# One decoder layer on one core: narrower waits of the cross attention's query projections, one meeting of the engines per stage end, semaphores cleared later, output stores awaited behind the join of the two expert paths

## The edit

The query projections of the half `b = 1` wait for two query pieces only; the key projection behind them waits for the third. The two attentions and the routing no longer clear their semaphores and meet again at their end: their semaphores go to a list `used`, which GpSimd clears at the start of its program in the next attention, while the others already work. What the self attention and the routing use is cleared by nobody. The routed expert path runs without a `Block`, and the wait for the output stores stands behind the join of the two paths.

```diff
-def phase_semaphores(nc, phase):
+def phase_semaphores(nc, phase, used=None):
     held = []
     def end():
+        if used is not None:
+            used.extend(held)
+            return
         nc.clear_and_free_semaphores(held)
         nc.all_engine_barrier()
...
+def clear_used(nc, used):
+    if used:
+        nc.clear_and_free_semaphores(list(used))
+        used.clear()
...
     # attention
     with ExitStack() as st:
-        sem = phase_semaphores(nc, st)
+        ended = list(used)
+        used.clear()
+        sem = phase_semaphores(nc, st, used)
...
     # attention, GpSimd's program, ahead of its first instruction
+            clear_used(nc, ended)
             if causal:
                 pool.sem_inc(rope_added, ROTATED)
...
     # attention, TensorE's program
                     if kind == "proj":
-                        if b == 1 and i == 0:
+                        if b == 1 and causal and i == 0:
+                            pe.wait_ge(wp_done, (kv + 1) * NWP + WP0)
+                        elif b == 1 and not causal and i == 0:
+                            pe.wait_ge(wp_done, kv * NWP + WP0 + WQ // 512)
+                        elif b == 1 and not causal and i == groups:
                             pe.wait_ge(wp_done, (kv + 1) * NWP + WP0)
                         project(h + 1, 1 - b, i, job, psJ[BANK[b][k]], jobs_back(h, k, last))
...
     # phase_ssm and phase_route
-        sem = phase_semaphores(nc, st)
+        sem = phase_semaphores(nc, st, used)
...
     # phase_moe_routed
-        named = phase_semaphores(nc, st)
+        taken = []
+        st.callback(lambda: [nc.release_semaphore(held) for held in taken])
+        def named(name):
+            taken.append(nc.alloc_semaphore(name=name))
+            return taken[-1]
...
-        block = st.enter_context(nc.Block())
-        @block.sync
-        def _(sp):
+        def sync_program(sp):
...
-                sp.dma_start(out[...], X[:, i, :]).then_inc(out_done, 16)
-            sp.wait_ge(out_done, 16 * NT)
+                sp.dma_start(out[...], X[:, i, :]).then_inc(out_landed, 16)
...
+        sync_program(nc.sync)
+        gpsimd_program(nc.gpsimd)
+        tensor_program(nc.tensor)
+        scalar_program(nc.scalar)
+        vector_program(nc.vector)
...
     # decoder_layer, behind If / Else
+        nc.sync.wait_ge(out_landed, 16 * NT)
```

More of the change, by code:

```diff
@@ L100, in split_banks, with phase_ssm @@
     return pe_job, act_job, dve_job, lo_done
-def phase_ssm(nc, X, XT, CT, x, ctxt, mask, W_in, W_out, log_A, W_dt, b_dt, consts, rope_in, weights, fetch, spare, wide, first, clear):
+def phase_ssm(nc, used, X, XT, CT, x, ctxt, mask, W_in, W_out, log_A, W_dt, b_dt, consts, rope_in, weights, fetch, spare, wide, first, clear):
     identF, causal, maskb, flag, ropeC, ropeS, zeros = consts
@@ L558, in phase_norm @@
 def phase_norm(nc, name, X, identF, XT=None, norm_w=None, layer=True, out=None, keep=None,
-               rows=None, fetch=(), landed=()):
+               rows=None, fetch=(), landed=(), out_landed=None):
     with ExitStack() as st:
@@ L587, in phase_norm @@
         kept = s("kept")
-        ms_done, me_done, rr_done, xw_done, out_done = (
-            s("ms_done"), s("me_done"), s("rr_done"), s("xw_done"), s("out_done"))
+        ms_done, me_done, rr_done, xw_done = s("ms_done"), s("me_done"), s("rr_done"), s("xw_done")
         rms = norm_w is not None
@@ L619, in _ @@
                     sp.wait_ge(ln_done, i + 1)
-                    sp.dma_start(out[i // TPB, (i % TPB) * P:(i % TPB + 1) * P, :], X[:, i, :]).then_inc(out_done, 16)
-                sp.wait_ge(out_done, 16 * NT)
+                    sp.dma_start(out[i // TPB, (i % TPB) * P:(i % TPB + 1) * P, :], X[:, i, :]).then_inc(out_landed, 16)
+                sp.wait_ge(out_landed, 16 * NT)
         @block.gpsimd
@@ L711, in head_loads, with attention @@
              Wv[:, bass.ds(kv * HD, HD)].rearrange("(k p) c -> p k c", p=P))]
-def attention(nc, name, X, XT, KVT, identF, weights, Wq, Wk, Wv, Wo, kv_heads, groups, keys, mask_of, flag, rope, ready=False, tail=None,
+def attention(nc, used, name, X, XT, KVT, identF, weights, Wq, Wk, Wv, Wo, kv_heads, groups, keys, mask_of, flag, rope, ready=False, tail=None,
               wo_raw=None, turned=None, route=None, banks=None, carried=None):
@@ L1814, in w13_split_pieces, with phase_route @@
     return [(W13[:, :, :, k, c:c + F // 2], W13raw[:, :, k, c:c + F // 2]) for c in (0, F // 2) for k in range(DC)]
-def phase_route(nc, W13raw, W13, W2raw, w2_load, arrived, lg, top, idx, p12, onehot, rank, row1, first_at,
+def phase_route(nc, used, W13raw, W13, W2raw, w2_load, arrived, lg, top, idx, p12, onehot, rank, row1, first_at,
                 expert, row_of, counts, over):
     with ExitStack() as st:
-        named = phase_semaphores(nc, st)
+        named = phase_semaphores(nc, st, used)
         sem = lambda n: named(f"route_{n}")
@@ L1943, in phase_moe_routed @@
 def phase_moe_routed(nc, X, X2, XT, XW, XPF, XP, XG, YG, identF, w1, w3, w2, W13raw, W13, W2raw, W2, p12, onehot,
-                     rank, row1, first_at, expert, row_of, counts, arrived, spare, out):
+                     rank, row1, first_at, expert, row_of, counts, arrived, spare, out, out_landed):
     with ExitStack() as st:
-        named = phase_semaphores(nc, st)
+        taken = []
[3 more added lines that the diff above has]
+            return taken[-1]
         sem = lambda n: named(f"rmoe_{n}")
@@ L2020, in phase_moe_routed @@
         combined, added = sem("combined"), sem("added")
-        half_done, stats_done, mv_done, ve_done, rstd_done, ln_done, out_done = (
-            sem("half_done"), sem("stats_done"), sem("mv_done"), sem("ve_done"), sem("rstd_done"), sem("ln_done"),
-            sem("out_done"))
+        half_done, stats_done, mv_done, ve_done, rstd_done, ln_done = (
+            sem("half_done"), sem("stats_done"), sem("mv_done"), sem("ve_done"), sem("rstd_done"), sem("ln_done"))
         w13_pieces = w13_split_pieces(W13, W13raw)
@@ L2111, in _, with gpsimd_program @@
                 sp.wait_ge(ln_done, i + 1)
[L2112 to L2116, removed]
+                sp.dma_start(out[i // TPB, (i % TPB) * P:(i % TPB + 1) * P, :], X[:, i, :]).then_inc(out_landed, 16)
+        def gpsimd_program(pool):
             pool.wait_ge(slots_done, 1)
@@ L2148, in _, with tensor_program @@
                 nc.gpsimd.tensor_tensor(shift[:, i:i + 1], negm[:, i:i + 1], rstd[:, i:i + 1], ALU.mult).then_inc(shift_done, 1)
-        @block.tensor
-        def _(pe):
+        def tensor_program(pe):
             def step(p, first, last_e):
@@ L2216, in _, with scalar_program @@
             over_experts(pe, step)
-        @block.scalar
-        def _(act):
+        def scalar_program(act):
             def rows_high():
@@ L2267, in _, with vector_program @@
                                      scale=rstd[:, i:i + 1]).then_inc(ln_done, 1)
-        @block.vector
-        def _(dve):
+        def vector_program(dve):
             def rows_low():
@@ L2586, in decoder_layer @@
         zeroed, kept = nc.alloc_semaphore(name="zeroed"), nc.alloc_semaphore(name="kept")
+        out_landed = nc.alloc_semaphore(name="out_landed")
+        used = []
         xg = XG.rearrange("(n p r) d -> n p r d", p=P, r=2)
@@ L2622, in decoder_layer @@
             weights, loads = attention_weights(nc, cross, "xa", 2, DCTX // P, xWq, xWk, xWv)
-            phase_ssm(nc, X, XT, CT, x, ctxt, mask, W_in, W_out, log_A, W_dt, b_dt,
+            phase_ssm(nc, used, X, XT, CT, x, ctxt, mask, W_in, W_out, log_A, W_dt, b_dt,
                       (identF, causal, maskb, flag, ropeC, ropeS, zeros), rope_in, weights, loads, X2, wide, first, cleared)
@@ L2626, in decoder_layer @@
                      [both.enter_context(nc.psum_tensor(f"att_psJ{i}", [P, 512], F32)) for i in range(3)])
-            attention(nc, "xa", X, XT, CT, identF, weights, xWq, xWk, xWv, xWo, 8, 2, S2,
+            attention(nc, used, "xa", X, XT, CT, identF, weights, xWq, xWk, xWv, xWo, 8, 2, S2,
                       lambda b, t: maskb[:, b, :], flag, None, ready=True, turned=wide,
@@ L2630, in decoder_layer @@
                             ((ropeC, ropeS), carried, 4)), banks=banks)
-        attention(nc, "sa", X, XT, XT, identF, (own_raw, own_split, own_in), wq, wk, wv, wo, 4, 4, S,
+        attention(nc, used, "sa", X, XT, XT, identF, (own_raw, own_split, own_in), wq, wk, wv, wo, 4, 4, S,
                   lambda b, t: causal[:, S - (t + 1) * P:S], None, (ropeC, ropeS), ready=True, wo_raw=own_wo,
@@ L2646, in decoder_layer @@
         over = sb("over", [P, 1], I32)
-        phase_route(nc, W13raw, W13, W2raw, (W2raw[:], w2[0].rearrange("(k p) d -> p k d", p=P), arrived[1]), arrived, lg,
+        phase_route(nc, used, W13raw, W13, W2raw, (W2raw[:], w2[0].rearrange("(k p) d -> p k d", p=P), arrived[1]), arrived, lg,
                     top, idx, p12, onehot, rank, row1, first_at, expert, row_of, counts, over)
```

(5 more changed lines are left out.)

## What the kernel has to compute

```python
x = layernorm(x + ssm(x))                    # W_in, decay per channel, scan over tokens, W_out
# cross attention: 16 query heads, 8 key/value heads, head width 128
q, k, v = x @ Wq, ctx @ Wk, ctx @ Wv         # 512 -> 2048, 256 -> 1024, 256 -> 1024
x = layernorm(x + softmax(q @ k.T / sqrt(128)) @ v @ Wo)
# feed-forward block: causal self attention with rotary positions, then experts
h = x + self_attention(rmsnorm(x) * norm1_w) # 16 query heads, 4 key/value heads
y = h + moe(rmsnorm(h) * norm2_w)            # 8 experts, the best 2 of each token, hidden width 1024
out = layernorm(x + y)
```

## The kernel as it stood

| | |
|---|---|
| measured time, median of 3 runs | 1399.34 us |
| time of the profiled execution | 1399.79 us |
| its span | 1398.2 us |
| PE busy | 1308.2 us (94%) |
| DVE busy | 1025.2 us (73%) |
| ACT busy | 809.7 us (58%) |
| POOL busy | 372.2 us (27%) |
| stretch 80 to 640 us (cross attention): PE, DVE, ACT busy | 543.95, 406.49, 351.64 of 560 us |
| the same stretch: granted TensorE clock | 1.00 of full speed |

### One profiled run, no edit

How to read it: one execution, slowest core, us unless ns; L and a number is a source line. 1 busy time by engine, 2 the same in 40 slices (tenths; PEclk the granted TensorE clock), 3 DMA queues, 4 the chain that set the end, 5 groups by cost and what they waited for, 6 DMA issues and landing times. The chain is left out here.

```text
span 1398.2 us, 24596 instructions
## 1 busy us (share of the span) xinstructions
PE 1308.2 (94%) x7941; PEld 714.1 (51%) x7941; DVE 1025.2 (73%) x1966; ACT 809.7 (58%) x1464; POOL 372.2 (27%) x605
## 2 busy tenths in 40 slices
PE   7988999999999999998897999999878999999993
PEld 4444444444444444443344555555445556666771
DVE  5847777777777777777788888898778655566676
ACT  5537566666666666666547666665754444345552
POOL 5402010111101020201367565564346000000025
PEclk9999999999999999999999999999988999999997
DMA  8618576767575757668434453535575865677653
GB/s 257 176 66 158 112 153 112 151 111 152 106 156 105 154 108 158 120 147 158 100 118 76 75 140 71 133 73 101 105 190 199 265 188 176 220 238 241 226 153 120
DMA packets 447644, 205.13 MB, mean 147 GB/s; under 512 B 396864, under 2 KB 411200, under 8 KB 447552
## 3 DMA queue, kind: packets, MB, share of 16 engines
q1 hardware_dynamic: 444416, 195.62, 59.1%
q0 software_dynamic: 2560, 8.39, 1.8%
q10 hardware_dynamic: 576, 0.00, 0.0%
HBM read 87.38 MB, written 16.45 MB: 74 GB/s over the span
## 5 line engine op out<-in xcount | busy, mean ns | idle before, releaser
L1619 DVE SCALAR_TENSOR_TENSOR X<-xa_SC,xa_rs,X 128x1024 f16<-128x1024 f32 x128 | 164.3, 1283 | 98.6 <-issue 97.9
L1419 ACT ACTIVATE X<-xa_SC,xa_rs 128x1024 f16<-128x1024 f32 x128 | 147.1, 1149 | 110.3 <-POOL xa_rs L1066 110.3
L1273 PE MATMUL xa_psS<-xa_KT,xa_QT 128*128 128x512 f16 x768 | 186.4, 379 | 6.0 <-DVE xa_mn L1661 4.6
L1285 PE MATMUL att_psO<-wide,xa_V 128*128 128x512 f16 x768 | 172.6, 382 | 8.1 <-DMA wide<-X 8.1
L1066 POOL TENSOR_SCALAR xa_rs<-xa_rc,flag 128x1 f32<-128x1 f32 x128 | 34.2, 267 | 517.7 <-DVE xa_rc L1612 517.7
L1661 DVE CUSTOM_DVE_ANT_0 xa_SC<-xa_psS,maskb 128x1024 f32<-128x1024 f32 x128 | 154.9, 1210 | 5.3 <-PE xa_psS L1273 3.2
L1441 ACT ACTIVATE xa_SC<-xa_SC,xa_mn 128x1024 f32<-128x1024 f32 x128 | 145.4, 1136 | 14.4 <-DVE xa_mn L1661 14.3
L1285 PEld LDWEIGHTS att_psO<-wide,xa_V 128*128 128x128 f16 x768 | 74.3, 98 | 102.7 <-issue 16.9
L1273 PEld LDWEIGHTS xa_psS<-xa_KT,xa_QT 128*128 128x128 f16 x768 | 73.4, 98 | 90.6 <-DVE xa_mn L1661 9.4
L1441 ACT ACTIVATE sa_SC<-sa_SC,sa_mn 128x128 f32<-128x128 f32 (+3 forms) x128 | 71.5, 559 | 67.3 <-DVE sa_mn L1661 67.1
L2166 PE MATMUL rmoe_psG<-rmoe_XGT,W 128*128 128x352 f16 (+6 forms) x768 | 108.4, 291 | 2.1 <-DVE rmoe_XGT L2274 2.1
(11 more groups left out here) (326 smaller groups left out, 2332.6 us busy)
## 6 DMA issues: line engine op xcount, KB each, us to landing
first<-in_L_ffn_w_dram SPq DMA_DIRECT2D x12, 2048.0 KB, 11.8
W2raw<-in_L_ffn_w_dram SPq DMA_DIRECT2D x8, 2048.0 KB, 9.2
expert_rows_dram<-zeros SPq DMA_DIRECT2D x10, 512.0 KB, 5.1
xa_WPraw<-in_L_xattn_Wq_dram SPq DMA_DIRECT2D x8, 512.0 KB, 4.7
xa_WOraw<-in_L_xattn_Wo_dram SPq DMA_DIRECT2D x8, 512.0 KB, 4.4
first<-in_L_ffn_wq_dram SPq DMA_DIRECT2D x4, 1024.0 KB, 7.6
first<-in_L_ffn_wo_dram SPq DMA_DIRECT2D x4, 1024.0 KB, 5.7
first<-in_L_ffn_w_dram SPq DMA_DIRECT2D x8, 512.0 KB, 5.0
```

Of the source, the lines that this page charges most:

```text
L1273: last = nc.tensor.matmul(psS[j % NSC][:, c:c + cw], QT[b][:, hq, g, t * P:(t + 1) * P], KT[b][:, hk, c:c + cw], start=(q == 0), stop=(q = ...
L1285: last = nc.tensor.matmul(psO[:, c:], V[b][:, hv, blk, :], PT[g % NPT][:, blk, hp, c:], start=(blk + q == 0), stop=(blk == NBLK - 1 and q ...
L1419: nc.scalar.activation(PN[j % NPN][:, 0:w // P, 0, :], by_block(SC[j % NSC], w), ACT.Identity, scale=rs[:, j % 4:j % 4 + 1]).then_inc(norm ...
L1619: nc.vector.scalar_tensor_tensor(out=PN[j % NPN][:, 0:w // P, 1, :], in0=by_block(SC[j % NSC], w), scalar=rs[:, j % 4:j % 4 + 1], in1=PN[j ...
```

## A guess before measuring

TensorE was taken to set the pace in cross attention, busy for 543.95 of 560 us. The terms 7.5 + 2.4 - 0.4 + 2.5 = 12 us, off 1399.3, gave 1387.3 us, range 1382 to 1392.5.

## On the chip

The edit saved 1.2% of the run time.

The changed kernel took 1380.84 us, the median of 4 runs (1379.71 to 1383.04), against 1399.74 us before (1397.55 to 1402.41, 4 runs). The ratio is 0.9875, with a 95% interval from 0.9861 to 0.9888: 17.5 us less, between 15.7 and 19.5; the two medians themselves lie 18.9 us apart. The profiled execution took 1381.3 us, with a span of 1379.7 us.

What follows compares the result with a forecast made beforehand.

Steps and rivals of the forecast that it cites:

- The step that failed is the one on the program's end: Program's end: of 7.6 us after the last store is issued, about 2 us of landing stays and 2.5 us is saved.
- the wait for the third weight piece sets TensorE back: Cross attention: TensorE sets the pace, and 7.5 of the 8.6 us in seven waits for GpSimd's third piece reach the end.
- The expected loss of 1.1 us to waits for VectorE's score reads: Cross attention: what is left of the 8.6 us after the 7.5 gained comes back as waits for VectorE's score reads.
- one meeting leaves half of the pause at a stage end: Four stage ends: one meeting leaves about half of the 1.26 us pause, which gives 4 x 0.6 = 2.4 us.
- 0.4 us given back by the late clearing: After a stage end: GpSimd's clearing ahead of its rotary sums may take back 0.4 us.
- what followed the store now runs beside it: Program's end: block's end, clearing, second meeting and join run beside the store's landing or vanish, estimated at 2.5 us.
- The strongest way to a slower time: Late clearing delays self attention, blockless code starts later, score reads take cross attention's gain: near 1404 us; slower had chance 0.03.

## Afterwards

### Why the prediction was right in its direction and too small in its size

The change takes some 17.5 us off 1399.7 us, and three things make it up. The largest is the narrowed wait of the cross attention's query projections: alone it took the kernel from 1399.64 to 1388.88 us (ratio 0.9922, 0.9903 to 0.9942), and it makes cross attention 9.4 us shorter. The second is the end of the program: the tail, from ScalarE's last instruction to the end, fell by 5.45 us, from 7.66 to 2.21, in the main because the engines no longer meet ahead of the jump over the code of the dense expert path. The third is one meeting and one clearing of semaphores less at four stage ends, 2.8 us. Together that is 17.6 us. The forecast was 1387.3 us, within 1382 to 1392.5; the median is 1380.84 us, just below the range. The sum was 5.6 us short of the parts: 2.95 at the program's end, 1.9 in cross attention and 0.8 at the stage ends. The step that failed is the one on the program's end; the loading of instructions behind the jump had no term in the sum.

**That the wait for the third weight piece sets TensorE back, and that 7.5 of its 8.6 us reach the end: right in its mechanism, and low by some 2 us.** TensorE was busy for 543.95 of 560 us there. In four profiled executions with the old wait cross attention took 630.46 to 632.09 us (mean 631.2), in four with the narrow one 621.27 to 622.79 (mean 621.8): 9.4 us. With the narrow wait alone TensorE's idle time from 82 to 640 us fell by 8.63 us, so the whole wait reached the end; the other 0.8 us lie within the spread of either four (1.6 and 1.5 us) and have no cause shown. The expected loss of 1.1 us to waits for VectorE's score reads did not come as a loss of time: these waits had 3.1 us before, 3.3 with the narrow wait alone and 4.6 in the changed kernel. The key projection found its piece 6.5 us early.

**That one meeting leaves half of the pause at a stage end, 2.4 us in all, with 0.4 us given back by the late clearing: right in kind, 0.8 us too small as a net gain.** The pauses went from 1.19, 1.26, 1.26 and 1.69 us to 0.33, 0.52, 0.54 and 1.22, together 2.79 us. No run takes the second meeting and the clearing apart. GpSimd, with the clearing ahead of its work, starts 0.47 us behind VectorE in self attention, but self attention did not become longer: 330.32 us before, 329.89 after. So the 0.4 us were not given back.

**That at the end the store's landing stays, and that block end, clearing, meeting and join beside it are worth 2.5 us: here the prediction failed.** The tail gave 5.45 us, and the reason was another one. The store is indeed what is left: 2.21 us. But block end, clearing and meetings by themselves cost about 1.1 us: without the code of the dense path, with all of them kept, the tail was 3.32 us. The rest, 4.3 us, was the jump over that code, which the sum had put at nothing. Before, all five engines met and only then jumped, and six packets of instructions came before the program ended, five of them at 1394.8 us, 2.3 us and more after the last store was written, with nothing else moving. In the changed kernel no engine waits for another at this place, and each can jump when its own part is done: of the packets of instructions in its last 20 us, four came before the last store was issued and three with it, and none in the last 1.7 us. With one meeting put back ahead of the jump, and nothing else, the tail went from 2.21 to 5.99 us. Not every engine's jump costs that: with SyncE jumping only behind the store's landing the tail stayed at 2.21 us. Which engines the late packets belong to isn't shown.
The Trainium skill, page "Runtime: NRT & Kernel Launch", section "Instruction fetch mechanics", says that a taken branch whose target isn't in the window of instructions at hand forces a DMA fetch before execution goes on. The traces agree: the tail with the dense path's code to jump over had six packets of instructions and 7.66 us, the one without that code none and 3.32 us.

**That what followed the store now runs beside it, because the wait for the stores stands behind the join: not shown, and against it two runs.** In the changed kernel the tail was 2.21 us with the wait ahead of the join and 2.21 us behind it. In the kernel before, moving the wait alone behind the join gave 0.4 us (7.66 to 7.27), where the store's 2 us were expected. Why it gave so little there stays open: the instructions then arrived 3.9 us after ScalarE's last instruction instead of 4.3, although no engine waited for the store any more ahead of the meetings, and no run separates what fills that time.

The strongest way to a slower time, that late clearing and a missing block delay the start of self attention and of the routed path, did not happen: both starts came earlier. The 1404 us given for it follow from no row.

### What to carry to other kernels

A wait belongs to the data that the next instruction reads: where one engine is busy for 97% of a stage, each microsecond of it that goes into a wait for a piece needed later reaches the end nearly whole. Ahead of a jump over much code, don't let the engines meet (3.8 us here): let each take the jump when its own work is done, so that the loading of the code behind it can fall into time in which others still work. And read the tail in the DMA view too: a gap with no data traffic, followed by packets of instructions, is time that no instruction row shows.

### What the runs showed of the hardware that wasn't expected

The loading of instructions behind a far jump cost some 4 us at the program's end: 5.99 against 2.21 us by one meeting ahead of the jump, that meeting's own time included, and 7.66 against 3.32 us by the dense path's code, which never ran. A stage that both kernels share took from 77.3 to 80.25 us from one execution to another; in the longest the granted clock was at 0.50 of full speed between 44 and 46 us, in the changed kernel's at 1.00, and in the six executions that kept it at 1.00 the stage took 77.3 to 78.3 us. A difference of 2 to 3 us between two single traces therefore has to be located before it is believed.
